# Building the normalised adjacency and the attention mask on GpSimd while the recurrent passes run

## What was changed

The four transposes, the scaled copy and the split at the start of the attention (the group `ahat`) are gone from TensorE, VectorE and ScalarE, and so are the diagonal blocks `loops` and the mask. GpSimd does this work as soon as the graph convolution has ended. It adds `Ath` and `Atl` back together, one chunk of 128x512 at a time. It adds the identity to one 128x128 block, multiplies by the row and the column of `dinv`, and writes the high and the low part back. It then makes the mask in four pieces. That is 24 instructions for the adjacency, four of them on 128x128, and four for the mask. GpSimd waits for the last `h_low` at batch 3 of the attention, where it did at batch 1.

```diff
-        loops = carve(SF, 5120, CH, P)
-        Th = carve(SF, 3072, CH, T)
+        hat = (deg_rows, carve(SF, 9216, T))
...
         def _(pool):
...
+            pool.wait_ge(gcn_o_split, NB)
+            pool.wait_ge(prep_done, GROUPS.index(("dinv", 0)) + 1)
+            for c in range(CH):
+                w, wd = hat[c % 2], hat[c % 2][:, c * P:(c + 1) * P]
+                if c >= 2:
+                    pool.wait_ge(hat_ready, c - 1)
+                pool.tensor_tensor(w, Ath[:, c, :].bitcast(F32), Atl[:, c, :].bitcast(F32), ALU.add).then_inc(hat_sum, 1)
+                pool.wait_ge(hat_sum, c + 1)
+                pool.tensor_tensor(wd, wd, ident[:, :], ALU.add).then_inc(hat_loop, 1)
+                pool.wait_ge(hat_loop, c + 1)
+                pool.tensor_tensor(w, w, dinv_all, ALU.mult).then_inc(hat_scaled, 1)
+                pool.wait_ge(hat_scaled, c + 1)
+                pool.tensor_scalar(w, w, dinv[:, c:c + 1], None, ALU.mult).then_inc(hat_value, 1)
+                pool.wait_ge(hat_value, c + 1)
+                pool.tensor_copy(Ath[:, c, :], w).then_inc(hat_hi, 1)
+                pool.wait_ge(hat_hi, c + 1)
+                pool.tensor_tensor(Atl[:, c, :], w, Ath[:, c, :].bitcast(F32), ALU.subtract).then_inc(hat_ready, 1)
+            pool.wait_ge(hat_ready, CH)
+            for c in range(CH):
+                pool.tensor_scalar(A[:, c, :], A[:, c, :], 0.0, NEG, ALU.is_equal, ALU.mult).then_inc(mask_ready, 1)
...
-                    if isinstance(b, int) and b == 1:
+                    if isinstance(b, int) and b == 3:
                         pool.wait_ge(h_split, SUB[SKIP + 1])
...
         def _(pe):
...
-                    elif kind == "ahat":
-                        pe.wait_ge(diag_ready, 2)
-                        mm = transposes4(BANKS[g], [loops[:, c, :] if t == c else A[:, t, c * P:(c + 1) * P]
-                                                    for t in range(CH)])
...
+                    if isinstance(st.j, int) and st.j == 2:
+                        pe.wait_ge(hat_ready, CH)
...
         def _(act):
...
-                    elif kind == "ahat":
-                        act.wait_ge(ahat_tmp, c + 1)
-                        i = act.activation(Ath[:, c, :], Th[:, c, :], ACT.Copy)
...
         def _(dve):
...
-                    elif kind == "ahat":
-                        dve.scalar_tensor_tensor(out=Th[:, c, :], in0=bk, scalar=dinv[:, c:c + 1], in1=dinv_all,
-                                                 op0=ALU.mult, op1=ALU.mult).then_inc(ahat_tmp, 1)
-                        continue
...
             dve.wait_ge(h_split, SUB[SKIP + 1])
-            for c in range(CH):
-                i = dve.tensor_tensor(loops[:, c, :], A[:, c, c * P:(c + 1) * P], ident[:, :], ALU.add)
-            i.then_inc(diag_ready, 1)
...
             def gat_between(j):
-                if j == 0:
-
-                    prepare(A_HAT)
                 if j == 1:
-                    for g in A_HAT:
-                        c = GROUPS[g][1]
-                        split_lo(Atl[:, c, :], Th[:, c, :], Ath[:, c, :]).then_inc(prep_done, 1)
-
-                    dve.tensor_scalar(A[:, :, :], A[:, :, :], 0.0, NEG, ALU.is_equal,
-                                      ALU.mult).then_inc(mask_ready, 1)
-                    dve.wait_ge(mask_ready, 1)
+                    dve.wait_ge(mask_ready, CH)
```

More of the change, by code:

```diff
@@ L330, in program @@
         gcn_hh = sem("gcn_h_hi")
-        ahat_tmp = sem("ahat_tmp")
+        hat_sum, hat_loop, hat_scaled = sem("hat_sum"), sem("hat_loop"), sem("hat_scaled")
+        hat_value, hat_hi, hat_ready = sem("hat_value"), sem("hat_hi"), sem("hat_ready")
         gate_mm = sem("gate_mm")
@@ L413, in program @@
                   ("colsum", 0), ("diag", 0), ("deg", 0), ("tw", 0), ("dinv", 0), ("bnw", 0), ("fold", 0),
[L414 to L417, removed]
+                  ("wih", 0), ("wih", 1), ("wih", 2), ("wih", 3), ("whh", 0), ("whh", 1), ("whh", 2)]
+        BANKS = [3, 4, 5, 6, 7, 7, 7] + [7] * 7 + [0, 1, 2, 3, 4, 5, 6]
+        BEFORE_GCN, LSTM_WEIGHTS = range(0, 4), range(14, 21)
         WITH_GCN = {2: range(4, 7), NB: range(7, 8), NB + 1: range(8, 9), NB + 2: range(9, 11),
```

## The program it belongs to

```python
for layer in (L0, L1, L2, L3):
    h = maximum(layernorm(x), 0)
    x = x + layer(h, adj)

# L0: graph convolution, then four recurrent passes
h = relu(adj @ (x @ Wg0 + bg0));  h = relu(adj @ (h @ Wg1 + bg1))
for p in 1..4:                       # an LSTM over windows of p nodes
    last = lstm_last(Wih[p-1], Whh[p-1], bias[p-1], windows(h, p))
    h[:, p-1::p] = last

# L1: graph attention
e = leaky_relu(s1[:, :, None] + s2[:, None, :], 0.2)
e = where(adj == 0, -inf, e);  x' = softmax(e) @ (h @ W)

# L2: normalised adjacency
A_norm = A + eye(n)
deg = sum(A_norm, 0) + sum(A_norm, 1) - diagonal(A_norm);  dinv = rsqrt(deg)
A_hat = A_norm * dinv[:, None] * dinv[None, :]
agg = A_hat @ features               # then two products with batch norms

# L3: causal attention with adj added to the scores
```

## Where the time went without the edit

| what | value |
|---|---|
| measured time, median of 3 runs | 904.37 us (901.26 to 907.21) |
| the profiled execution's own time | 902.46 us |
| its span | 900.7 us |
| PE busy | 785.8 us (87%) |
| DVE busy | 666.3 us (74%) |
| ACT busy | 592.9 us (66%) |
| POOL busy | 239.8 us (27%) |
| graph convolution, about | 0 to 165 us |
| recurrent passes, about | 165 to 430 us |
| graph attention begins, about | 430 us |

### Profiler output for the unedited kernel

The page is one execution under the profiler, slowest core; times in us unless marked ns, Lnnn a source line. Parts: engine busy times, 40 slices in busy tenths (PEclk is TensorE's granted clock), DMA queues, the critical chain, the costliest instruction groups (busy, mean ns, idle before and its releaser), DMA issues.

```text
span 900.7 us, 14229 instructions
## 1 busy us (share of the span) xinstructions
PE 785.8 (87%) x3852; PEld 610.0 (68%) x3852; DVE 666.3 (74%) x1822; ACT 592.9 (66%) x1225; POOL 239.8 (27%) x737
## 2 busy tenths in 40 slices
PE   3999998889999999999579999989887776999986
PEld 3788876667779898777356666657665324777774
DVE  4687766598777777676779989985776564787873
ACT  3365543697777666565378899985665655877773
POOL 4444410000000000010645554415663004333220
PEclk9899999999999999999659999999999886999999
DMA  8400000000000000000000000001000000001101
GB/s 225 126 0 0 0 1 1 0 0 1 1 0 1 1 1 0 1 1 0 1 1 1 1 1 1 0 1 44 4 1 0 0 0 1 24 28 33 35 24 47
DMA packets 21450, 13.71 MB, mean 15 GB/s; under 512 B 749, under 2 KB 19866, under 8 KB 21402
## 3 DMA queue, kind: packets, MB, share of 16 engines
q1 hardware_dynamic: 21402, 13.13, 5.2%
HBM read 8.94 MB, written 4.19 MB: 15 GB/s over the span
## 4 chain that ended last, share of the span: by engine, by line
PE 53%; DVE 16%; issue 12%; ACT 11%; POOL 4%; DVEq 1%; DMA 1%; ACTq 0%; POOLq 0%; SPq 0%
PE bank L309 12%; PE bank L311 12%; PE bank L310 12%; PE bank L680 7%; PE bank L523 5%; ACT scratch_f L890 3%; PE bank L686 3%; DVE scratch_f L1237 2%; ACT scratch_f L302 2%; ACT scratch_f L899 1%; DVE ln_stats L265 1%; ACT scratch_f L1046 1%; POOL ln_root L288 1%; DVE z_kept L1449 1%; DVE x_stream L1302 1%
## 5 line engine op out<-in xcount | busy, mean ns | idle before, releaser
L890 ACT ACTIVATE scratch_f<-bank,lstm_bias 128x512 f32<-128x512 f32 (+1 forms) x252 | 147.3, 639 | 25.2 <-PE bank L311 18.2
L523 PE MATMUL bank<-ident,scratch_f 128*128 128x128 f32 x720 | 108.8, 290 | 48.9 <-ACT scratch_f L1046 16.2
L302 ACT ACTIVATE scratch_f<-x_stream,ln_bias,ln_rstd 128x128 f32 (+1 forms) x256 | 104.8, 482 | 46.9 <-POOL ln_bias L294 46.9
L523 PEld LDWEIGHTS bank<-ident,scratch_f 128*128 128x128 f32 x720 | 86.0, 148 | 72.0 <-issue 26.3
L493 POOL TENSOR_TENSOR scratch_f<-col_hi,col_lo 128x512 f32 (+1 forms) x16 | 34.7, 2172 | 309.2 <-DVE col_lo L1253 279.6
L309 PE MATMUL bank<-col_hi,scratch_r 128*128 (+2 forms) x252 | 94.2, 374 | 6.7 <-ACT scratch_f L890 4.2
L680 PE MATMUL bank<-scratch_f 128*128 128x512 f32 (+3 forms) x256 | 95.8, 517 | 3.8 <-DVE scratch_f L1286 3.8
L309 PE MATMUL bank<-scratch_r 128*128 128x512 f32 (+4 forms) x224 | 84.8, 379 | 12.0 <-DVE state_lo L1253 8.6
L310 PE MATMUL bank<-col_lo,scratch_r 128*128 (+2 forms) x252 | 93.5, 371 | 0.0
L311 PE MATMUL bank<-col_hi,scratch_r 128*128 (+2 forms) x252 | 93.2, 370 | 0.0
L309 PE MATMUL bank<-adjT_hi,scratch_r 128*128 128x512 f32 x192 | 79.4, 413 | 13.7 <-DVE scratch_r L1391 9.4
(11 more groups left out here) (187 smaller groups left out, 1832.0 us busy)
## 6 DMA issues: line engine op xcount, KB each, us to landing
x_stream<-in_x SPq DMA_DIRECT2D x16, 256.0 KB, 5.2
out_x<-x_stream SPq DMA_DIRECT2D x16, 256.0 KB, 2.3
adj_rows<-in_adj SPq DMA_DIRECT2D x2, 1024.0 KB, 6.2
scratch_f<-in_L_gnn_Whh SPq DMA_DIRECT2D x1, 768.0 KB, 9.5
scratch_f<-in_L_gnn_W SPq DMA_DIRECT2D x2, 128.0 KB, 2.3
scratch_f<-in_L_gnn_Wqkv SPq DMA_DIRECT2D x1, 192.0 KB, 3.2
scratch_f<-in_L_gnn_Wg SPq DMA_DIRECT2D x2, 64.0 KB, 6.0
gat_w<-in_L_gnn_W SPq DMA_DIRECT2D x1, 64.0 KB, 1.8
```

Of the source, the lines that this page charges most:

```text
L302: i = act.activation(N[:, st.ring(lag, ring), c, :], X[:, bass.ds(b, 1), c, :].rearrange("p o d -> p (o d)"), ACT.Relu, bias=nbias[:, r, c ...
L523: mm = pe.transpose(bank[bk][:, i * P:(i + 1) * P], s, ident[:, :])
L890: i = act.activation(tile_view(TG[:, k, g, :], p), tile_view(bank[4 * k + g], p), ACT.Tanh, bias=lstm_bias[:, p - 1, g:g + 1], scale=1.0 i ...
```

## Measured

The kernel now needs 0.71% more time.

| | before | after |
|---|---|---|
| measured time, median of 12 runs | 902.75 us | 910.13 us |
| lowest and highest | 900.43 to 907.21 us | 907.06 to 912.97 us |
| ratio to before, 95% interval | | 1.0071 (1.0053 to 1.0088) |
| span of the profiled execution | 900.7 us | 909.4 us |

The change makes the kernel 0.7% slower, about 7 us. The direction was forecast. The forecast was 922 us, 18 us above the 904.4 us of the kernel before, so the size was about four tenths of what was forecast.

A forecast was written before the change was run, and what follows sets the result against it. VectorE and ScalarE were taken to bound the first recurrent pass, and VectorE, then the layer-norm chain, the attention's start. 904.4 + 24 (VectorE held by GpSimd) - 6 (attention's start) gave about 922 us, between 902 and 938 us.

The forecast's parts named there:

- VectorE and ScalarE bound the first recurrent pass: In the first recurrent pass VectorE and ScalarE set the time, busy 13.4 and 13.8 of 15 us.
- A GpSimd instruction makes VectorE wait: In the first recurrent pass the two engines take turns; beside a GpSimd addition a 0.43 us cast took 2.25 us.
- Only plain tensor_tensor instructions and casts are held, and scalar_tensor_tensor is not: Beside GpSimd additions, casts and plain tensor_tensor wait; a scalar_tensor_tensor started just before one kept its usual 0.69 us.
- 28 GpSimd instructions at 1 us each, less 4 us of slack, give 24 us: First recurrent pass: each holds VectorE 1 us on average (nothing to 2 us), 28 us, some 4 us into slack.
- The start of the attention gains 5 to 7 us: Removed diagonal blocks, ScalarE copies and VectorE split hold back the second batch's normalisation about 5 us; gain 5 to 7 us.

## Afterwards

### Why the prediction was right in direction and wrong in size

The forecast was 922 us, between 902 and 938 us: 24 us lost in the first recurrent pass and 6 us gained at the start of the attention, on 904.4 us. The kernel took 910.1 us, within that range, but 7 us slower and not 18 us.

The main cause of the 7 us is shown: GpSimd's work holds up VectorE's instructions in the first recurrent pass. The changed kernel took 910.1 us. With the 28 GpSimd instructions left out, and everything else of the change in place, it took 900.6 us, against 902.8 us before. So GpSimd's work beside the first recurrent pass costs 9.6 us, and the rest of the change saves 2.2 us by the medians (1.7 to 5.5 us by the interval of that ratio).

- **VectorE and ScalarE bound the first recurrent pass: right.** They were busy 8.90 and 9.22 of 10 us in a stretch before. After, VectorE was busy for all 10 us and ScalarE for 5.05 us.
- **A GpSimd instruction makes VectorE wait: right.** VectorE's casts of 128x512 went from 419 to a mean of 776 ns. When GpSimd computed 38 powers of 128x4 instead, busy for 43 us at the same place, every one of 14 casts took 415 to 418 ns and the kernel took 898.3 us. So it is not GpSimd's being busy that holds VectorE; that it is the amount of data moved is the likely reason, but the operation changed together with the size. The Trainium skill, page "SBUF — State Buffer", section "Who interferes with whom", states that VectorE and GpSimd share a pair of ports. It names casts in a two-port mode, and two-input instructions against a GpSimd instruction that reads SBUF. This trace agrees on which instructions are held. The page also says that the one that comes second is blocked for the whole instruction of the first. A GpSimd multiplication of 1.34 us fits that, as the cast that started 0.13 us behind it took 1.50 us. The powers, 1.13 us long on average, do not, since they held nothing for that long, and here the measurement decides.
- **Only plain tensor_tensor instructions and casts are held, and scalar_tensor_tensor is not: wrong.** It was read from one instruction that took its usual 0.69 us at 390.60 us, but that one had started 0.16 us ahead of GpSimd's, and so it was GpSimd that waited (2.52 us in place of 2.15 us). In the changed kernel `h_value`, such an instruction in every step of the recurrence, took up to 1.77 us and 1.38 us in the mean of four rounds, in place of 0.69 us. Of the 11.6 us that VectorE was held in four rounds, 6.9 us fell on this kind of instruction (`h_value`, and `cell`, which computes the new cell state). Taken alone, this error would make the forecast too small, so it does not explain the miss.
- **28 GpSimd instructions at 1 us each, less 4 us of slack, give 24 us: this is the step that failed.** They cost 9.6 us, 0.34 us each. Two things were off.
  - First, the hold of each instruction. 1 us was midway between nothing and 2 us, and the GpSimd additions of 128x512 that it was read from take 2.15 us undisturbed and had stretched a cast from 0.43 to 2.25 us. They read the columns with a stride of four elements. The same operation on contiguous rows took 1.27 us and a cast 0.61 us when nothing interfered, and the 128x128 additions 0.46 us. GpSimd bore a part of the waiting too: its 24 instructions for the adjacency took 30.3 us, where they would take 25.9 us at the times of the first chunk. The other 21 instructions (below) held VectorE by 0.55 us each. How much of the lower hold comes from the shorter instructions and how much from the shared waiting was not separated.
  - Second, the number that could hold VectorE in the pass. The first seven of the 28 ran from 161.0 to 169.1 us, while VectorE split the recurrent weights out of PSUM. Its seven instructions took 4.27 us there, against 4.28 us before. One small instruction beside them took 1.34 us in place of 0.29 us, and the first `cell` of the pass came 0.4 us later.
  - The other 21 held VectorE by 11.6 us in four rounds: 5.5 us on `h_value`, 1.4 us on `cell`, 1.2 us on the subtractions and 3.5 us on the casts, each eight times the growth of the mean. The slack was smaller than the 4 us assumed: 1.7 us came back, as the waits for ScalarE's tanh shrank from 2.0 to 0.3 us. That leaves 9.9 us, near the 9.5 us by which the pass grew (to the first cast of the second pass).
- **The start of the attention gains 5 to 7 us: right in mechanism, a little too large.** From the last subtraction of the recurrent passes to the first output of the attention it took 42.1 us, against 46.3 us, a gain of 4.2 us. The first addition to the stream comes 2.7 us sooner and the second batch's scale 5.2 us sooner (10.9 us behind the last subtraction, 16.1 us before).
- **Left out of the sum: the earlier column sum of batch 1.** Letting GpSimd start it before the recurrent passes end put it beside VectorE's last `h_value`, which took 1.75 us in place of 0.69 us. That is 1.06 us lost on the chain that the start of the attention waits for. It stands in the traces of the changed kernel, of the one without the GpSimd work and of the one with the mask put back. No run took it out alone.

The sum by the changed kernel's trace: 9.5 us lost in the first pass, 1.1 us at the last `h_value`, about 1.5 us in the last pass (below) and 0.4 us ahead of the first pass, less 4.2 us and less 0.6 us in the rest, is 7.7 us. The last output is 7.7 us later than before. The 0.4 us is not GpSimd's cost: without its work that `cell` came 0.9 us later than before. Across the runs the change is 7.4 us.

### What to carry to other kernels

An idle GpSimd is no free engine while VectorE works on SBUF. Here both slowed down while GpSimd worked on tiles of 128x512 beside the recurrent passes, and the loss landed on whatever VectorE feeds. Before moving elementwise work there, look at what VectorE runs beside it: instructions with two inputs in SBUF and casts were held, instructions with one of two inputs in PSUM were not. A share of idle time on VectorE is not slack if the engine is a link in a chain. The same work in the second pass, where VectorE was busy 11.5 of 15 us, cost 11.1 us, against 9.5 us in the first, where it was busy 13.4 of 15 us. To judge whether an instruction was held by another, compare which of the two started first, and take the price of a GpSimd instruction from one with the same strides.

### What the hardware showed that was not expected

The same GpSimd addition of 128x512 took 1.27 us on contiguous rows and 2.15 us when it gathered columns with a stride of four elements. GpSimd's multiplication by a column took 1.57 us undisturbed, longer than its addition of two full tiles.

A power of 128x4 kept GpSimd busy for 1.0 to 1.1 us and held nothing on VectorE for that time.

In the last recurrent pass TensorE waits 2.0 us for `state_lo`, as VectorE's cast is held by the first column sum. In three of the six profiled executions (the changed kernel, the one without the GpSimd work, the one with it in the second pass) the granted clock then fell for a few us. In the other three it stayed at 1.00. Two stretches of the changed kernel:

```profile
403.00:406.00 3.00, 1.75 (x4) 1.46 (x5) 2.20 (x4) 0.63 (x1) 0.19 (x1) 0.71 0.02 5
406.00:409.00 3.00, 3.00 (x11) 2.35 (x11) 1.46 (x4) 2.18 (x4) 0.00 (x0) 0.72 0.00 0
```

From the first cast of the second pass to the last `h_low`, the changed kernel took 218.3 us and the one with the mask put back 216.8 us, where the clock did not fall. The dip is thus worth about 1.5 us. A mean of 0.71 is a stretch partly at 1.2 and partly at 2.4 GHz. The Trainium skill, page "TensorE: Matmul & The Clock Gate", section "Part 1: The HAM clock gate (the "warmup" mystery)", states that the clock falls to half after idleness. The wait ahead of the dip agrees, but the same wait of 2.0 us in the kernel before left the clock at 1.00, so what decides it is not settled here.

The clock also fell ahead of the recurrent passes, at the end of the graph convolution, where the six kernels do the same work. From 150 to 160 us the granted clock had a mean of 0.83 in the changed kernel, 0.67 in the one with the powers and 0.70 in the one with the mask put back, and 1.00 in the other three. The first `cell` came at 169.66, 174.33 and 173.36 us in these three, and at 168.42 to 170.13 us in the others. So the length of a pass is read from one landmark to the next, and not from the start time of a single one.
